# Attention LSTM and experts: x's half product moved behind the second group's gates, 1/sum moved into the selection matrix

## The edit

In each turn, x's half product is issued behind `attn_gates(kb, t, 1)` and not ahead of it, and on odd turns z's transpose is issued ahead of it. The attention sums leave PSUM by a plain ScalarE copy for both groups, group 1's in the same turn. VectorE scales the selection matrix by 1/sum (128x32) instead. `b_out` is a row 8 of the copied sums, with a row of the selection that comes to 154 x 1/154; the tanh has no bias operand.

```diff
+    c[R, C_OUT:C_OUT + NB] = PC
...
+            pool.memset(bo[:, :], 0.0).then_inc(s_pm, 1)
...
-            act.dma_start(bo[:, :], b_out).then_inc(s_bw, 16)
+            act.wait_ge(s_pm, 1)
+            act.dma_start(bo[R:R + 1, :], b_out.rearrange("h one -> one h")).then_inc(s_bw, 16)
...
-            def scale_values(t):
-                act.wait_ge(s_vl, 2 * t + 1)
-                act.wait_ge(s_rd, 2 * t + 1)
-                act.activation(vs[0][:, :], ps_val[0], ACT.Copy, scale=rden[0][:, 0:1]).then_inc(s_vs[0], 1)
+            def copy_values(k, g):
+                act.wait_ge(s_vl, k + 1)
+                act.copy(vs[g][:, :], ps_val[g]).then_inc(s_vs, 1)
...
-                act.activation(attn_all[:, t, g * NB:(g + 1) * NB], ps_atT[g], ACT.Tanh, bias=bo[:, 0:1])\
+                act.activation(attn_all[:, t, g * NB:(g + 1) * NB], ps_atT[g], ACT.Tanh)\
...
-                scale_values(t)
+                copy_values(2 * t, 0)
                 attn(2 * t, t, 0)
+                copy_values(2 * t + 1, 1)
...
+            for g in range(G):
+                dve.memset(ps_row[g], 0.0).then_inc(s_ms, 1)
+                dve.tensor_copy(ps_val[g], bo[:, :]).then_inc(s_ms, 1)
...
-            def one_over_sum(k, g):
+            def shares(k, g):
                 dve.wait_ge(s_dn, k + 1)
                 dve.reciprocal(rden[g][:, :], den[g][:, :]).then_inc(s_rd, 1)
-            def scale_values(k, g):
-                dve.wait_ge(s_vl, k + 1)
                 dve.wait_ge(s_rd, k + 1)
-                dve.tensor_scalar(vs[g][:, :], ps_val[g], rden[g][:, 0:1], None, ALU.mult).then_inc(s_vs[g], 1)
+                dve.tensor_scalar(share[g][:, :], sel_out, rden[g][:, 0:1], None, ALU.mult).then_inc(s_sh, 1)
...
-                if t >= 1:
-                    scale_values(kb - 2, 1)
...
             def transpose_attn(k, g):
-                pe.wait_ge(s_vs[g], k // G + 1)
+                pe.wait_ge(s_vs, k + 1)
+                pe.wait_ge(s_sh, k + 1)
                 for q in range(J):
-                    last = mm(ps_atT[g][quadrant(q), :], vs[g][:, quadrant(q)], sel, start=False, stop=True,
+                    last = mm(ps_atT[g][quadrant(q), :], vs[g][:, quadrant(q)], share[g][:, :], start=False, stop=True,
...
                     transpose_attn(kb - 2, 1)
+                if t % 2 == 1 and n >= 2:
+                    transpose_z(n - 2)
+                if t >= 1:
+                    attn_gates(kb, t, 1)
                 if n + 2 < STEPS2:
                     x_gate_rows(n + 2, t % 2)
-                if t >= 1:
-                    attn_gates(kb, t, 1)
                 if t % 2 == 0 and n >= 1:
                     transpose_y(n - 1)
-                if t % 2 == 1 and n >= 2:
-                    transpose_z(n - 2)
```

More of the change, by code:

```diff
@@ L43 @@
 C_SEL = C_ID + 128
-C_SEL2 = C_SEL + NB
+C_OUT = C_SEL + NB
+C_SEL2 = C_OUT + NB
 C_FOLD = C_SEL2 + NB
@@ L63, in constants @@
             c[row, C_SEL + half * NC + pair] = 1
+            c[row, C_OUT + half * NC + pair] = 1
             c[row, C_SEL2 + 2 * pair + half] = 1
+    c[R, C_OUT:C_OUT + NB] = PC
     for r in range(128):
@@ L93, in xattn_moe @@
         sel = cst[:, C_SEL:C_SEL + NB]
+        sel_out = cst[:, C_OUT:C_OUT + NB]
         sel2 = cst[:, C_SEL2:C_SEL2 + NB]
@@ L120, in xattn_moe @@
         onesf = sb("onesf", [B, 128], F32)
-        bo = sb("bo", [128, 1], F32)
+        bo = sb("bo", [128, 128], F32)
         ew = sb("ew", [128, E, 128], F32)
@@ L138, in xattn_moe @@
         rden = [sb(f"rden{g}", [128, 1], F32) for g in range(G)]
+        share = [sb(f"share{g}", [128, NB], F32) for g in range(G)]
         aw = [sb(f"aw{g}", [128, PAD + 2 * NB], F32) for g in range(G)]
@@ L218, in xattn_moe @@
         s_rd = sem("rden_ready")
+        s_sh = sem("shares_ready")
         s_eT = sem("exp_transposed")
@@ L221, in xattn_moe @@
         s_vl = sem("values_ready")
-        s_vs = [sem(f"values_scaled{g}") for g in range(G)]
+        s_vs = sem("values_copied_out")
         s_aT = sem("attn_transposed")
@@ L345, in _ @@
         def _(pool):
+            pool.memset(bo[:, :], 0.0).then_inc(s_pm, 1)
             pool.memset(mhalf[:, :], -0.5).then_inc(s_pm, 1)
             pool.memset(zsum[:, :], 0.0).then_inc(s_zs, 1)
-            pool.wait_ge(s_pm, 1)
+            pool.wait_ge(s_pm, 2)
             def pack_tails(g):
@@ L664, in _ @@
                     scale_x_gates(n + 2, t % 2)
-                one_over_sum(ka, 0)
+                shares(ka, 0)
                 place_weights(kb, 1)
                 sum_exp(kb, 1)
-                one_over_sum(kb, 1)
+                shares(kb, 1)
                 if t % 2 == 0 and n >= 1:
@@ L676, in _ @@
                     ln1_mean_var(n + 3)
-            scale_values(TURNS - 1, 1)
             ln2_add(STEPS2 - 1)
@@ L904, in _ @@
             pe.wait_ge(s_vc, 10)
+            pe.wait_ge(s_ms, 3 * G)
             for t in range(T):
```

## The computation

```python
def attend(h):
    q = h @ Wq.T
    alpha = softmax(einsum('bc,bsc->bs', q, context))
    ctx = einsum('bs,bsc->bc', alpha, context)
    return tanh(concatenate([ctx, h], -1) @ Wout.T + b_out)
def step(carry, x_t):
    h, c, attn = carry
    gates = concatenate([x_t, attn], -1) @ W_ih.T + b_ih + h @ W_hh.T + b_hh
    i, f, g, o = split(gates, 4, -1)
    c = sigmoid(f) * c + sigmoid(i) * tanh(g)
    h = sigmoid(o) * tanh(c)
    return (h, c, attend(h)), attend(h)
x = x + scan(step, layernorm(x))
x = x + sum_e gate_e * gelu(layernorm(x) @ expert_w[e].T + expert_b[e])   # top 2 of 8
```

## The kernel as it stood

| what | value |
|---|---|
| median of three runs | 1167.19 us (1165.28 to 1167.21) |
| the profiled execution's own time | 1168.07 us |
| its span in the trace | 1166.3 us |
| PE (matmul) busy | 1110.9 us, 95% |
| PEld (weight load) busy | 788.1 us, 68% |
| DVE (VectorE) busy | 753.3 us, 65% |
| ACT (ScalarE) busy | 538.7 us, 46% |
| granted TensorE clock | 0.999 of full speed |
| L626 DVE, group 1's sums scaled out of PSUM | x128, 350 ns each |
| L466 ACT, group 0's sums scaled out of PSUM | x128, 367 ns each |
| L770 PE, x's half product, two matmuls | x256, 431 ns each |

### Its profile

The page is one execution under the profiler, slowest core; times in us unless marked ns, Lnnn a source line. Parts: engine busy times, 40 slices in busy tenths (PEclk is TensorE's granted clock), DMA queues, the critical chain, the costliest instruction groups (busy, mean ns, idle before and its releaser), DMA issues.

```text
span 1166.3 us, 71526 instructions
## 1 busy us (share of the span) xinstructions
PE 1110.9 (95%) x31688; PEld 788.1 (68%) x31688; DVE 753.3 (65%) x3408; ACT 538.7 (46%) x1805; POOL 235.1 (20%) x583
## 2 busy tenths in 40 slices
PE   4999999999999999999999999999999999989998
PEld 2677777777777777777777777767777777754443
DVE  3566666666665666666666666666666666559998
ACT  1344444444444444444444444444444444449887
POOL 1001111111111111111111111111111111029997
PEclk9999999999999999999999999999999999999999
DMA  6111111111111111111111111111111111101222
GB/s 234 55 49 45 50 45 47 45 49 45 48 45 49 43 45 49 43 49 45 50 48 44 45 49 43 49 44 50 45 47 45 49 48 45 31 23 55 74 73 73
DMA packets 80742, 61.48 MB, mean 53 GB/s; under 512 B 9392, under 2 KB 75184, under 8 KB 79920
## 3 DMA queue, kind: packets, MB, share of 16 engines
q1 hardware_dynamic: 79712, 55.47, 15.4%
q10 hardware_dynamic: 720, 1.44, 0.4%
HBM read 35.91 MB, written 20.97 MB: 49 GB/s over the span
## 4 chain that ended last, share of the span: by engine, by line
PE 76%; DVE 13%; ACT 6%; issue 3%; DMA 1%; SPq 0%; POOL 0%; ACTq 0%
PE bank L875 17%; PE bank L850 14%; PE bank L950 9%; PE bank L868 8%; PE bank L831 7%; PE bank L770 7%; PE bank L838 5%; PE bank L883 3%; ACT tg L447 3%; DVE aw L606 3%; ACT tc L460 3%; DVE terms L598 3%; DVE hT L613 2%; DVE h L610 2%; DVE tg L601 2%
## 5 line engine op out<-in xcount | busy, mean ns | idle before, releaser
L850 PE MATMUL bank<-keys,hT 128*8 128x154 f32 (+3 forms) x8192 | 336.1, 295 | 18.1 <-DVE hT L613 12.6
L875 PE MATMUL bank<-vals,aw 128*8 128x128 f32 (+3 forms) x8192 | 297.5, 273 | 0.7 <-issue 0.5
L850 PEld LDWEIGHTS bank<-keys,hT 128*8 128x8 f32 (+3 forms) x8192 | 186.2, 89 | 109.1 <-DVE hT L613 63.4
L875 PEld LDWEIGHTS bank<-vals,aw 128*8 128x8 f32 (+3 forms) x8192 | 201.5, 88 | 5.2 <-issue 3.0
L440 ACT ACTIVATE expo<-masked,neg_max 128x154 f32<-128x154 f32 x256 | 108.9, 425 | 198.9 <-DVE neg_max L593 198.9
L447 ACT ACTIVATE tg<-bank 128x128 f32<-128x128 f32 x256 | 71.1, 278 | 119.8 <-PE bank L831 119.5
L617 DVE TENSOR_REDUCE den<-expo 128x1 f32<-128x154 f32 x256 | 79.0, 309 | 63.0 <-ACT expo L440 63.0
L470 ACT ACTIVATE ctx_attn<-bank,bo 128x32 f32<-128x32 f32 x256 | 73.7, 288 | 95.1 <-PE bank L883 94.6
L372 POOL TENSOR_TENSOR zsum<-zsum,z 128x128 f32<-128x128 f32 x63 | 28.7, 456 | 428.0 <-DVE z L646 428.0
L868 PE MATMUL bank<-tails,aw 128*8 128x128 f32 x2048 | 103.7, 274 | 10.6
L950 PE MATMUL bank<-zT,ew 128*128 128x512 f32 (+2 forms) x260 | 113.5, 588 | 0.3 <-DVE acc L727 0.2
(11 more groups left out here) (100 smaller groups left out, 1730.0 us busy)
## 6 DMA issues: line engine op xcount, KB each, us to landing
x_gate_rows<-x_rows SPq DMA_DIRECT2D x128, 128.0 KB, 1.9
x_gates<-x_gate_rows SPq DMA_DIRECT2D x256, 64.0 KB, 2.1
ctx_attn<-in_ctx_dup SPq DMA_DIRECT2D x4, 1024.0 KB, 13.6
xb<-in_x_tbd SPq DMA_DIRECT2D x64, 64.0 KB, 2.9
xo<-in_x_tbd SPq DMA_DIRECT2D x16, 256.0 KB, 2.5
out<-res SPq DMA_DIRECT2D x16, 256.0 KB, 2.0
xa<-in_x_tbd SPq DMA_DIRECT2D x63, 64.0 KB, 2.8
wf<-in_w_gates ACTq DMA_DIRECT2D x1, 832.0 KB, 13.5
```

Of the source, the lines that this page charges most:

```text
L850: last = mm(ps_row[g][rows_of(j, width), :], pair_of(hT[g], j * NP + i, i), keys[:, g * J * NP + j * NP + i, :], start=(i == NP - 1), stop ...
L875: last = mm(ps_val[g][rows_of(j, width), :], pair_of(aw[g], j * NP + i, i), vals[:, g * J * NP + j * NP + i, :], start=False, stop=(i == 0 ...
```

## A guess before measuring

The prediction took two tight chains meeting at TensorE's transpose of group 0's exponentials as the bound. A net 0.19 us a turn, the low end of its bounds, over 126 turns gave 24 us: 1191 us, between 1166 and 1211.

## Timing with the edit

The kernel now needs 0.69% more time.

The changed kernel takes 1173.45 us (median of five, 1171.77 to 1175.29), against 1166.56 us of the kernel before in the same session: a ratio of 1.0069, 95% interval 1.0052 to 1.0086. It is slower by 6.9 us. The prediction was 1191 us.

The account below looks back on a forecast made before the run.

Parts of the forecast that it names:

- Where the turn is tight: TensorE at the transpose of group 0's exponentials: both groups' chains are tight, so later group 0 scores move the whole turn.
- What the order gains and costs: TensorE's new order: group 1's gates 0.15 us earlier, group 0's scores 0.28 to 0.48 us later, odd turns regaining about 0.1.
- The other parts change little: Attention sums: ScalarE copy (367 ns) replaces VectorE's scaling (350 ns), group 1's sums perhaps 0.05 us earlier; added VectorE scaling fits waits.
- The way to a faster kernel: x's product fits TensorE's 0.53 us wait, group 0's exponential has slack, gates gain 0.15 us a turn: 1148 us; faster 0.17.
- The added VectorE scaling fits into waits: VectorE's new scaling in each turn was claimed to fit into existing waits; no separate size given.

## Review

### Why the prediction was right in direction and wrong in size

A loss of 24 us was forecast, and 7 us came. The main cause of the slower time is the new place of x's half product. With TensorE's order alone changed, the kernel took 1193.3 us against 1166.1, 27 us more. What the change gives back is in ScalarE's steps: with everything but the order changed it took 1159.8 us, 6 us less, and in the new order those steps are worth about 20 us (1193.3 against 1173.4, in two sessions), so that 7 us remain.

- **Where the turn is tight: right.** The prediction said that group 0's scores, row maximum and exponential release the transpose of the exponentials 2.14 us later, and that a later start of the scores moves the turn. In the kernel before, the changed one and the three variants that leave x's product ahead of the scores (the new order alone, the rest of the change alone, the tanh's bias operand put back), this stretch has the same median, 2.15 us; the transpose's wait for the exponential grew from 11.9 us in 63 turns to 57.2 us in 127.

- **What the order gains and costs: right in total, and in part by luck.** The prediction forecast group 1's gates 0.15 us earlier and group 0's scores 0.28 to 0.48 us later on even turns, about 0.1 less on odd ones. With the order alone changed the gates came 0.15 us earlier (0.68 us after group 1's last product, the one that turns its attention sums into columns, instead of 0.83), and the stretch from gates to scores grew from 0.62 and 0.72 to 1.09 us: scores 0.32 and 0.22 us later by the medians, a mean turn 0.21 us longer (7.99 against 7.78). The luck: two terms inside the forecast were off in opposite directions. Behind x's product y's transpose starts 0.32 us later, where 0.43 to 0.63 was taken, and the scores start 0.41 us after that transpose, where 0.26 was taken. The reason for the cost: ahead of the gates, x's product ran while TensorE waited for group 1's tanh, and held the gates back by only 0.15 us; behind them it stands ahead of group 0's scores, whose exponential the next transpose then waited for in 125 turns. z's transpose moved too, on odd turns only; the even turns, where x's product moves alone, grew by more (0.32 us against 0.16 by the medians). The Trainium skill, TensorEngine Tiling (Array Packing), section Tiling Modes, says that a change of the tiling mode drains TensorE. The traces agree in kind, with 0.20 us idle between the gates (32 columns of weights) and x's product (128) and 0.27 us ahead of the scores (8) in the changed kernel, and none between x's product and the transpose behind it (128 both).

- **"The other parts change little", 0.05 us a turn: the step that failed.** They gave back about 0.15 us a turn (7.99 to 7.84), three times as much. Two sizes were missed. First, the price of the copy was taken from the row of the scaled one, 367 ns, by which it would even be longer than VectorE's 350; so the 0.05 us did not follow from these rows. The plain copy takes 265 ns, and group 1's last product came 0.08 us earlier. Second, and larger, the tanh without its bias operand was given no gain at all; it fell from 288 to 197 ns. With the bias operand alone put back, as zeros, the tanh took 287 ns again, group 1's gates came 0.09 us later, and the kernel took 1185.6 us, 12 us above the changed one. The Trainium skill, ScalarE: Activation LUTs, section What ACT_TABLE_LOAD costs, says that each operand of one value per partition adds about 93 ns to an ACTIVATE; the traces agree, with 90 ns for the bias operand put back alone. (The copy became 102 ns shorter, but there the instruction changed too, from an ACTIVATE with a scale to a COPY.)

- **An interaction that a sum of parts does not hold.** The shorter tanh of group 1 is worth its full 0.09 us only in the new order. In the old one the gates stand behind x's product, 0.83 us after group 1's last product with either tanh; the short tanh ended 0.29 us before them, the long one 0.20 us. So the order's +27 us and the sums' -6 us became +7 and not +21.

- **The way to a faster kernel** that the prediction named was that x's product fits into TensorE's wait for group 1's h and that group 0's exponential has slack. The wait was filled: in the changed kernel group 1's scores follow group 0's without a pause. But the exponential had no slack, as it is what its transpose waited for in 127 turns. Nor did it help to put x's product into that wait itself: with the product behind group 0's scores the kernel took 1196.7 us. The product with the idle time ahead of it took 0.90 us there, where TensorE had waited 0.53 us in an even turn of the kernel before.

- **The added VectorE scaling fits into waits: right.** It takes 0.24 us twice a turn, and the stretch from the transpose of group 1's exponentials to its weighted values has the same median, 0.73 us, with and without it.

### What to carry to other kernels

Independent work ahead of a step that waits anyway can be nearly free, and the same work behind that step can delay all that follows: here x's product held the gates back by 0.15 us in the old place and the scores by 0.32 us net in the new one. Before moving such work, write down what the engine would do in the old place, and what waits for it in the new one. On a recurrent path look at the operands of each ACTIVATE and not only at its size: the 128x128 tanh of the gates took 278 ns, the attention's 128x32 one 288 with a bias operand and 197 without. Price a change of several parts on the order that results, since a part that is hidden in the old order can count in the new one.

### What was not expected of the hardware

A bias operand of one value per partition costs a ScalarE tanh about 90 ns whatever it holds: a 128x32 tanh took 288 ns with `b_out`, 287 ns with a column of zeros, and 197 ns without the operand. On TensorE the cost of one piece of work depends on its neighbours. x's half product delayed its successor by 0.32 us where a transpose with weights of the same 128x128 shape followed, in the changed kernel, and by 0.63 us where products with 32 or 8 columns of weights followed: group 1's gates in the kernel before, and group 1's scores with x's product behind group 0's. Between two sets of scores it took 0.90 us, with 0.27 us of idle time ahead of it.
